# Three changes of order in the turns of a two-layer windowed-attention kernel, and a copy divided between two engines

## The chip, the cores and the metric

The program runs on one core of one Trainium2 chip. The metric is the device time of one execution in microseconds (us). The kernel before takes 1676.08 us (median of 3 runs, 1675.32 to 1677.77).

## The reference

Thirty-two samples of 128 tokens and 128 features go through two residual blocks. The first is a mixture of gated networks followed by a routed mixture of experts; the change does not touch it. The second conditions each sample with one of 64 matrices and then runs two layers of attention and feed-forward, with each sample a sequence of 128. What such a layer computes:

```
h = shift_token(x)                     # lower half of the features from the token before
q, k, v = split(h @ wqkv, 3)           # 8 heads of 64
q = l2norm(q) * qs ; k = l2norm(k) * ksc
q, k = rotary_xpos(q, k)
sim = 8 * q @ k.T, masked to a local window
o = softmax(sim) @ v
x = x + o @ wo
h = layernorm(shift_token(x)) * lg + lb
a, g = split(h @ w1 + b1, 2)           # 341 + 341 columns
x = x + (a * gelu(g)) @ w2 + b2
```

## The kernel before

`mixtures` computes the first block and ends about 894 us into the span. `inner_layers` does the rest. It has one instruction list for each engine, written out by hand, and semaphores between them; no scheduler moves anything. Each list is a loop over *turns* t = 0 to 76. A turn starts the attention of one sample and layer (64 of them: 32 samples, two layers) and carries on those of the turns before: projections of q, k and v of sample n = t; transposes of q and k of sample t-1 (`transpose_qk`); scores of t-2; exponentials of t-3 (`exps`, eight heads, one instruction each); transposes of the probabilities of t-4 (`transpose_p`), their copy to SBUF (`copy_p`, into `pT`) and the product with v (`values`); and for t-5 the transposes of the output, their copy (`copy_o`) and the output projection (`out_proj`).

The feed-forward works on *tiles* of four samples, 16 in all (8 a layer). Tile g has its phases at the turns 9 + 4g + phase, so every turn is of one of four kinds, by what it does to the newest tile:

- **mean turn** (phase 0): TensorE's `mean` ends the turn. `up` 0 and 1 of the tile before run in it too.
- **variance turn** (phase 1): VectorE's `centre` makes `hc`; ScalarE's `square_rows` squares it into `lsq`; TensorE's `variance` (L1340) ends the turn, into bank F. `up` 2 of the tile before runs early in the turn, also into bank F, and VectorE's `product(g-1, 2)` (L1706) reads it there, so `variance` waits for that product (`hm_done`).
- **root turn** (phase 2): ScalarE's `inverse_root` (Ln at L1495, Exp at L1497, each with a table load), VectorE's `scaled` (L1694), ScalarE's `round_rows` (L1502), VectorE's `low_of_rows` (L1699), and `gate` 0 at the end of TensorE's turn. `down` of the tile two before runs between `transpose_p` and `out_proj`.
- **gate turn** (phase 3): the three Gelus on ScalarE (L1541), then a table load and all eight exponentials at the end of ScalarE's turn.

TensorE's order in a turn: projections (L1256 to L1258), `scores` (L1285), `transpose_qk` (L1295), `slot_one` (ups and gates), `transpose_o` (L1304), `transpose_p` (L1313), `slot_two`, `out_proj` (L1320), `values` (L1328), `slot_three` (mean, variance or gate 0). The transposes of q and k, the transposes of the probabilities and the products with v write the same two banks X and X+1, one after the other: `transpose_p` waits for `copy_qk` (L1529, ScalarE), `values` for `copy_p` (L1676, VectorE), the next `transpose_qk` for `normalise_o` (L1644, VectorE).

ScalarE's order before: inverse root or gelu 0, `squares` (L1507), `copy_v` (L1512), three exponentials (L1522), `copy_qk`, one exponential, `copy_o` (L1535), `round_rows`, four exponentials, `square_rows` (L1547), `shift` (L1487, L1488), and in the first seven turns `condition` (L1558). In the gate turn the eight exponentials come last. VectorE: `normalise_o`, `residual` (L1649), `centre` (L1688), `maxima` (L1653), `rotate` (L1664), `sum_squares` (L1670), `scaled`, `copy_p`, `low_of_rows`, products, `add_mask` (L1682). GpSimd normalises q and k (L1199 to L1207) and makes the low parts of the rounded inputs.

Ahead of turn 0, TensorE transposes the mixed rows of tiles 0 and 1 (L1383), VectorE adds them to the state (L1730), and TensorE conditions tile 0 (L1390).

Of the kernel before, what the change touches and what calls it, by code (L numbers as in the profile page):

```python
# [18 lines left out]
ACT = mybir.ActivationFunctionType  # L19
# [18 lines left out]
HEADS, DH, INNER = 8, 64, 512  # L38
# [1003 lines left out]
def inner_layers(nc, a, ctx, xT, zT, xh, cst, wbig, ps, y_rows, y_scattered, sel_loaded, layers_loaded, small):  # L1042
# [3 lines left out]
    def sem(name):  # L1046
        return ctx.enter_context(nc.semaphore(name))
# [14 lines left out]
    rnorm, qkn_ready = sem("rnorm"), sem("qkn_ready")  # L1062
    t_ready, t_copied = sem("t_ready"), sem("t_copied")
    s_mm, mask_done, max_done, exp_done = sem("s_mm"), sem("mask_done"), sem("max_done"), sem("exp_done")
    pt_ready, pt_copied, v_copied = sem("pt_ready"), sem("pt_copied"), sem("v_copied")
    o_ready, recip_done, o_normed = sem("o_ready"), sem("recip_done"), sem("o_normed")
    ot_ready, ot_copied, wo_ready, resid = sem("ot_ready"), sem("ot_copied"), sem("wo_ready"), sem("resid")

# [43 lines left out]
    QK, VO, X, SC, F, F2 = 0, 2, 3, 5, 7, 1  # L1112
# [14 lines left out]
    def in_turn(t, lag):  # L1127

        n = t - lag
        return n if 0 <= n < NS else None  # L1130
# [108 lines left out]
    def _(pe):  # L1239
# [67 lines left out]
        def transpose_p(t, n):  # L1307
            pe.wait_ge(exp_done, n + 1)
            pe.wait_ge(t_copied, min(t - LAG_T + 1, NS))
            at_least(pe, o_normed, n)  # L1310
            for half in range(2):
                for k in range(HALVES):
                    mm = pe.transpose(ps[:, X + half, k * S:(k + 1) * S], prob[:, n % 2, half * HALVES + k, :], ident)  # L1313
            mm.then_inc(pt_ready, 1)

        def out_proj(n):
            pe.wait_ge(ot_copied, n + 1)
# [4 lines left out]
            mm.then_inc(wo_ready, 1)  # L1322

        def values(n):
            pe.wait_ge(pt_copied, n + 1)
            for k in range(HEADS):
                at = k % HALVES * (DH + 1)
                mm = pe.matmul(ps[:, X + k // HALVES, at:at + DH + 1], pT[:, k, :], vst[:, n % RING, head(k), :],  # L1328
                               start=True, stop=True)
            mm.then_inc(o_ready, 1)  # L1330
# [98 lines left out]
                condition(t + 1, F2)  # L1429

        def slot_three(t):
            for phase, do in ((0, mean), (1, variance), (2, lambda g: gate(g, 0))):
                g = tile_in(t, phase)
                if g is not None:
                    if g == 0 and phase == 0:
                        pe.wait_ge(b1_done, 1)
                    do(g)
            g = tile_in(t, 7)
            if g is not None and last_layer(g) >= 0:
                result(t, g)  # L1440
# [2 lines left out]
        pe.matmul(ps[:, F, 0:NB], biases[:, :], onehot[:, :], start=True, stop=True).then_inc(bias_ready, 1)  # L1443
        pe.wait_ge(sel_loaded, 16 * NB)
        transpose_mix(0, 5)
        transpose_mix(1, 6)
        condition(0, 3)
        pe.wait_ge(lo_split, 3)
        pe.wait_ge(const_done, 7)
        pe.wait_ge(bias_done, 1)  # L1450
        for t in range(TURNS):
            n = in_turn(t, 0)
            if n is not None:
                projections(t, n)
            n = in_turn(t, LAG_S)
            if n is not None:
                scores(n)
            n = in_turn(t, LAG_T)
            if n is not None:
                transpose_qk(t, n)  # L1460
            slot_one(t)
            n = in_turn(t, LAG_WO)
            if n is not None:
                transpose_o(t, n)
            n = in_turn(t, LAG_PT)
            if n is not None:
                transpose_p(t, n)
            slot_two(t)
            n = in_turn(t, LAG_WO)
            if n is not None:  # L1470
                out_proj(n)
            n = in_turn(t, LAG_PV)
            if n is not None:
                values(n)
            slot_three(t)

    @block.scalar
    def _(act):
# [36 lines left out]
        def exps(n, heads):  # L1515
            if n is None:
                return
            if heads[0] == 0:
                act.wait_ge(max_done, n + 1)
                at_least(act, pt_ready, n - 1)  # L1520
            for k in heads:
                e = act.activation(prob[:, n % 2, k, :], sm[:, n % 2, k, :], ACT.Exp, bias=nmax[:, n % 2, k:k + 1])  # L1522
            if heads[-1] == HEADS - 1:
                e.then_inc(exp_done, 1)
# [7 lines left out]
        def copy_o(n):  # L1532
            act.wait_ge(ot_ready, n + 1)
            at_least(act, wo_ready, n)
            act.activation(oT[:, :], ps[:, VO, :], ACT.Copy).then_inc(ot_copied, 1)  # L1535

        def gelu(g, c):
            cw = CH[c]
# [41 lines left out]
        for t in range(TURNS):  # L1580
# [13 lines left out]
            if n is not None:  # L1594
                squares(n)
                copy_v(n)
            if g is None:
                exps(e, (0, 1, 2))
            n = in_turn(t, LAG_T)
            if n is not None:  # L1600
                copy_qk(n)
            if g is None:
                exps(e, (3,))
            else:
                gelu(g, 1)
            n = in_turn(t, LAG_WO)
            if n is not None:
                copy_o(n)
            m = tile_in(t, 2)
            if m is not None:  # L1610
                round_rows(m)
            if g is None:
                exps(e, (4, 5, 6, 7))
            m = tile_in(t, 1)
            if m is not None:
                square_rows(m)
            n = in_turn(t, LAG_H)
            if n is not None:
                shift(n)
# [16 lines left out]
    def _(dve):  # L1636
# [34 lines left out]
                .then_inc(ss_sum, 1)  # L1671

        def copy_p(n):
            dve.wait_ge(pt_ready, n + 1)
            at_least(dve, o_ready, n)
            dve.tensor_copy(pT[:, :, :].rearrange("j n i -> j (n i)"), ps[:, X:X + 2, :].rearrange("s n d -> s (n d)"))\  # L1676
                .then_inc(pt_copied, 1)

        def add_mask(n):
            dve.wait_ge(s_mm, n + 1)  # L1680
# [182 lines left out]
```

## Time and profile before

| what | value |
|---|---|
| median of 3 runs | 1676.08 us |
| profiled execution | 1681.98 us, its span 1679.8 us |
| mean granted TensorE clock | 0.974 |
| TensorE matmul busy | 1548.8 us (92%) |
| VectorE, ScalarE, GpSimd busy | 1252.5, 1039.6, 1038.1 us |
| `inner_layers` in the span | about 894 to 1680 us |

The span is what lies between the first and the last instruction of the trace; the time is measured around it, 2.2 us longer. The page's busy share of TensorE is over the ends of matmuls as the profiler models them, so a wait is better read from the timeline, where each row gives the start, the length, and in brackets the idle time before it and what ended it. Weight loads (PEld) are rows of their own.

### The profile page before, as it was taken

What the parts mean: (1) busy time and instruction counts of PE and PEld (TensorE: products, weight loads), DVE (VectorE), ACT (ScalarE), POOL (GpSimd) and SP (SyncE); (2) the same over time, 40 slices, a digit from 0 to 9 for tenths busy, and PEclk for the clock granted to TensorE, in tenths of its full rate; (3) what the DMA queues carried; (4) which work ended last, traced back from release to release, by engine and by line L of the source; (5) the groups of instructions that cost most, each with busy time, mean ns of one, the idle gap of its engine ahead of it and who ended that gap; (6) DMA issues with size and microseconds to landing.
All of it is one profiled execution on the core that took longest, in us unless ns stands there. A gap on an engine that the chain in (4) does not pass through costs nothing. (4 is left out here: it accounts for less than half of the span.)

```text
span 1679.8 us, 26279 instructions
## 1 busy us (share of the span) xinstructions
PE 1548.8 (92%) x8784; PEld 1247.8 (74%) x8784; DVE 1252.5 (75%) x1852; ACT 1039.6 (62%) x1980; POOL 1038.1 (62%) x798
## 2 busy tenths in 40 slices
PE   7999999999999993999994699999999999999986
PEld 5888888888888882777773587777777777787774
DVE  6777777787778774677773777888888888888862
ACT  4555555555555551566662667777777777777763
POOL 4353357534834555366654888877778777887730
PEclk9999999999999997899996999999999999999998
DMA  7435323122321202355552100000000000000000
GB/s 203 179 129 193 106 74 101 59 84 63 101 71 56 79 19 76 106 158 153 161 176 80 32 1 1 1 1 2 1 1 2 1 1 2 7 7 8 8 7 19
DMA packets 93433, 106.23 MB, mean 63 GB/s; under 512 B 12747, under 2 KB 74677, under 8 KB 92021
## 3 DMA queue, kind: packets, MB, share of 16 engines
q1 hardware_dynamic: 80772, 75.59, 14.2%
q0 software_dynamic: 8304, 26.88, 5.0%
q10 hardware_dynamic: 4224, 2.10, 0.5%
q8 instruction: 71, 1.16, 0.3%
q14 instruction: 62, 0.50, 0.1%
HBM read 69.08 MB, written 35.46 MB: 62 GB/s over the span
## 5 line engine op out<-in xcount | busy, mean ns | idle before, releaser
L492 PE MATMUL ps<-xl,whi 128*128 128x512 f32 x898 | 333.6, 401 | 1.7 <-DVE xl L991 1.7
L681 ACT ACTIVATE hh<-ps 128x512 fp32r<-128x512 f32 x288 | 172.5, 599 | 252.2 <-DVE ps L775 252.2
L780 DVE TENSOR_TENSOR hl<-ps,hh 128x512 fp32r<-128x512 f32 x288 | 199.2, 692 | 122.3 <-ACT hh L681 118.0
L492 PE MATMUL ps<-xh,whi 128*128 128x512 f32 x576 | 233.2, 405 | 7.2 <-DVE xl L793 3.6
L419 POOL TENSOR_TENSOR zT<-zT,m_buf 128x512 f32<-128x512 f32 x64 | 82.8, 1294 | 246.7 <-DVE m_buf L786 246.4
L492 PE MATMUL ps<-xh,wlo 128*128 128x512 f32 x576 | 227.7, 395 | 0.0
L775 DVE TENSOR_TENSOR ps<-s_buf,ps 128x512 f32<-128x512 f32 x288 | 199.8, 694 | 28.4 <-PE ps L492 23.4
L1199 POOL TENSOR_TENSOR wbig<-wbig 128x1024 f32<-128x1024 f32 x64 | 151.6, 2369 | 111.9 <-issue 83.7
L492 PEld LDWEIGHTS ps<-xl,whi 128*128 128x128 f32 x898 | 166.9, 190 | 34.1 <-issue 2.1
L1203 POOL TENSOR_TENSOR rr<-ssm,minus_half 128x16 f32<-128x16 f32 x64 | 187.8, 2934 | 5.3
L675 ACT ACTIVATE s_buf<-ps 128x512 f32<-128x512 f32 x288 | 172.3, 598 | 22.6 <-PE ps L492 22.6
L1522 ACT ACTIVATE smp<-smp,nmax 128x128 f32<-128x128 f32 x512 | 166.3, 393 | 7.8 <-DVE nmax L1653 7.3
L492 PE MATMUL ps<-hh,whi 128*128 128x512 f32 x357 | 141.0, 395 | 1.3 <-DVE hl L780 1.3
L492 PE MATMUL ps<-hl,whi 128*128 128x512 f32 x357 | 140.8, 394 | 0.0
L492 PE MATMUL ps<-hh,wlo 128*128 128x512 f32 x357 | 139.6, 391 | 0.0
L438 POOL DMA_INDIRECT y_rows<-m_buf,stage x92 | 89.7, 975 | 72.5 <-DVE m_buf L997 42.9
L492 PEld LDWEIGHTS ps<-xh,whi 128*128 128x128 f32 x576 | 109.0, 189 | 33.6 <-DVE hl L780 6.2
L1328 PE MATMUL ps<-vst,pT 128*128 128x65 f32 x1024 | 124.0, 275 | 8.6 <-DVE pT L1676 8.6
L1664 DVE TENSOR_TENSOR wbig<-ps,tab_c 128x1024 f32<-128x1024 f32 x64 | 78.4, 1224 | 68.0 <-ACT wbig L1507 68.0
L1328 PEld LDWEIGHTS ps<-vst,pT 128*128 128x128 f32 x1024 | 120.1, 193 | 12.0 <-DVE pT L1676 12.0
L492 PEld LDWEIGHTS ps<-xh,wlo 128*128 128x128 f32 x576 | 109.1, 189 | 26.0
L1207 POOL TENSOR_TENSOR qkn<-wbig,rr 128x1024 f32<-128x1024 f32 x64 | 122.3, 1912 | 8.5
(203 smaller groups left out, 3557.8 us busy)
## 6 DMA issues: line engine op xcount, KB each, us to landing
slot_rows<-wbig SPq DMA_DIRECT2D x10, 1690.0 KB, 7.7
wlo<-low_w POOLq DMA_DIRECT2D x23, 704.0 KB, 4.6
stage<-L_cond_Wg SPq DMA_DIRECT2D x32, 256.0 KB, 2.7
stage<-L_cond_Wu SPq DMA_DIRECT2D x32, 256.0 KB, 3.0
stage<-L_cond_Wd SPq DMA_DIRECT2D x32, 256.0 KB, 4.2
stage<-slot_rows SPq DMA_DIRECT2D x23, 260.0 KB, 4.4
low_w<-low SPq DMA_DIRECT2D x16, 256.0 KB, 4.5
zT<-x SPq DMA_DIRECT2D x8, 256.0 KB, 5.7
```

Source lines behind the costliest of these rows:

```text
L419: pool.tensor_tensor(zT[:, tile(t)], zT[:, tile(t)], m_buf[:, n % MR, :], ALU.add).then_inc(acc_done, 1)
L438: pool.indirect_dma_start(y_rows, bass.IndirectOffsetOnAxis(ap=zr[:, i % ZR, q, D:D + 1].bitcast(I32), axis=0), yrow[:, i % 2, q * D:(q + ...
L492: mm = pe.matmul(out, lhs[0:rows, cols], rhs, start=start and k == 0, stop=stop and k == 2)
L675: act.activation(s_buf[:, c % 2, :], ps[:, G[c % 2], :], ACT.Silu).then_inc(s_ready, 1)
L681: act.activation(hh[:, c, :], ps[:, U[c % 2], :], ACT.Copy).then_inc(hi_ready, 1)
L775: dve.tensor_tensor(ps[:, U[c % 2], :], s_buf[:, c % 2, :], ps[:, U[c % 2], :], ALU.mult).then_inc(h_ready, 1)
L780: dve.tensor_tensor(hl[:, c, :], ps[:, U[c % 2], :], hh[:, c, :].bitcast(F32), ALU.subtract).then_inc(lo_ready, 1)
L1199: pool.tensor_tensor(rot[:, :], t1[:, :], t2[:, :], ALU.add).then_inc(radd, 1)
L1203: pool.tensor_tensor(rr[:, :], ssm[:, :], minus_half[:, :], ALU.pow).then_inc(rnorm, 1)
L1207: pool.tensor_tensor(qkn[:, :].rearrange("s (h d) -> s h d", d=DH), rot[:, :].rearrange("s (h d) -> s h d", d=DH), rr[:, :].unsqueeze(2).t ...
L1328: mm = pe.matmul(ps[:, X + k // HALVES, at:at + DH + 1], pT[:, k, :], vst[:, n % RING, head(k), :], start=True, stop=True)
L1522: e = act.activation(prob[:, n % 2, k, :], sm[:, n % 2, k, :], ACT.Exp, bias=nmax[:, n % 2, k:k + 1])
```

## The change

Four things change, all in `inner_layers`:

1. In the root turn, ScalarE runs `copy_qk` ahead of every exponential (before: after three), then two exponentials, and the other six after `round_rows`.
2. In the variance turn, ScalarE squares the rows right after `copy_v`, and TensorE runs `variance` between `out_proj` and `values`, not behind `values`.
3. TensorE conditions tile 0 ahead of the transposes of tile 1's mixed rows.
4. The copy of the transposed probabilities is divided: heads 0 to 3 (bank X) by ScalarE behind `copy_o`, heads 4 to 7 (bank X+1) by VectorE where the whole copy stood. There are two semaphores for each direction, and `values` waits for the second half between head 3 and head 4.

```diff
-    pt_ready, pt_copied, v_copied = sem("pt_ready"), sem("pt_copied"), sem("v_copied")
+    pt_ready = [sem("pt_ready0"), sem("pt_ready1")]
+    pt_copied, v_copied = [sem("pt_copied0"), sem("pt_copied1")], sem("v_copied")
...
-            mm.then_inc(pt_ready, 1)
+                mm.then_inc(pt_ready[half], 1)
...
         def values(n):
-            pe.wait_ge(pt_copied, n + 1)
             for k in range(HEADS):
+                if k % HALVES == 0:
+                    pe.wait_ge(pt_copied[k // HALVES], n + 1)
...
-            for phase, do in ((0, mean), (1, variance), (2, lambda g: gate(g, 0))):
+            for phase, do in ((0, mean), (2, lambda g: gate(g, 0))):
...
         transpose_mix(0, 5)
+        condition(0, 3)
         transpose_mix(1, 6)
-        condition(0, 3)
...
                 out_proj(n)
+            if tile_in(t, 1) is not None:
+                variance(tile_in(t, 1))
...
-                at_least(act, pt_ready, n - 1)
+                at_least(act, pt_ready[1], n - 1)
...
+        def copy_p(n):
+            act.wait_ge(pt_ready[0], n + 1)
+            at_least(act, o_ready, n)
+            act.activation(pT[:, 0:HALVES, :].rearrange("j n i -> j (n i)"), ps[:, X, :], ACT.Copy)\
+                .then_inc(pt_copied[0], 1)
...
                 copy_v(n)
-            if g is None:
+            k = tile_in(t, 1)
+            if k is not None:
+                square_rows(k)
+            if g is None and m is None:
                 exps(e, (0, 1, 2))
...
-                exps(e, (3,))
+                exps(e, (0, 1) if m is not None else (3,))
...
-            m = tile_in(t, 2)
+            n = in_turn(t, LAG_PT)
+            if n is not None:
+                copy_p(n)
             if m is not None:
                 round_rows(m)
             if g is None:
-                exps(e, (4, 5, 6, 7))
-            m = tile_in(t, 1)
-            if m is not None:
-                square_rows(m)
+                exps(e, (2, 3, 4, 5, 6, 7) if m is not None else (4, 5, 6, 7))
...
         def copy_p(n):
-            dve.wait_ge(pt_ready, n + 1)
+            dve.wait_ge(pt_ready[1], n + 1)
             at_least(dve, o_ready, n)
-            dve.tensor_copy(pT[:, :, :].rearrange("j n i -> j (n i)"), ps[:, X:X + 2, :].rearrange("s n d -> s (n d)"))\
-                .then_inc(pt_copied, 1)
+            dve.tensor_copy(pT[:, HALVES:HEADS, :].rearrange("j n i -> j (n i)"), ps[:, X + 1, :])\
+                .then_inc(pt_copied[1], 1)
```

How the rows move on TensorE in a variance turn of layer 1, from the last projection on; before (L1320 is `out_proj`, L1328 `values`, L1340 `variance`):

```order
L1285 MATMUL ps<-qkT 128x128 x8
L1295 MATMUL ps<-cst,qkn 128x128 x8
L1263 MATMUL ps<-gh,wh 85x512
L1264 MATMUL ps<-gh,xh 85x512
L1265 MATMUL ps<-gw,wh 85x512
L1304 MATMUL ps<-cst,on 128x128 x4
L1313 MATMUL ps<-cst,smp 128x128 x8
L1320 MATMUL ps<-oT,wbig 128x128 x4
L1328 MATMUL ps<-vst,pT 128x65 x8
L1340 MATMUL ps<-wbig,ones_d 128x512
L1256 MATMUL ps<-wh,sh 128x512
```

The same place after the change, where the lines are numbered one or two higher (L1321 `out_proj`, L1342 `variance`, L1330 `values`):

```order
L1286 MATMUL ps<-qkT 128x128 x8
L1296 MATMUL ps<-cst,qkn 128x128 x8
L1264 MATMUL ps<-gh,wh 85x512
L1265 MATMUL ps<-gh,xh 85x512
L1266 MATMUL ps<-gw,wh 85x512
L1305 MATMUL ps<-cst,on 128x128 x4
L1314 MATMUL ps<-cst,smp 128x128 x8
L1321 MATMUL ps<-oT,wbig 128x128 x4
L1342 MATMUL ps<-wbig,ones_d 128x512
L1330 MATMUL ps<-vst,pT 128x65 x8
L1257 MATMUL ps<-wh,sh 128x512
```

The variance has moved ahead of the products with v, so the next turn's projections follow those directly.

ScalarE in the root turn, from Exp of the inverse root to the shift; before (`qkT` is `copy_qk`, `oT` is `copy_o`, `gh` is `round_rows`, `smp` are exponentials):

```order
L1497 ACTIVATE ps<-ps 128x512
L1507 ACTIVATE wbig<-ps 128x1024
L1512 ACTIVATE vst<-ps 128x8x64
L1522 ACTIVATE smp<-smp,nmax 128x128 x3
L1529 ACTIVATE qkT<-ps 128x1024
L1522 ACTIVATE smp<-smp,nmax 128x128
L1535 ACTIVATE oT<-ps 128x512
L1502 ACTIVATE gh<-ps 128x512
L1522 ACTIVATE smp<-smp,nmax 128x128 x4
L1487 ACTIVATE sh<-zT 64x128
```

The same place after the change (`pT` is ScalarE's half of the copy of the probabilities):

```order
L1501 ACTIVATE ps<-ps 128x512
L1511 ACTIVATE wbig<-ps 128x1024
L1516 ACTIVATE vst<-ps 128x8x64
L1533 ACTIVATE qkT<-ps 128x1024
L1526 ACTIVATE smp<-smp,nmax 128x128 x2
L1539 ACTIVATE oT<-ps 128x512
L1544 ACTIVATE pT<-ps 128x512
L1506 ACTIVATE gh<-ps 128x512
L1526 ACTIVATE smp<-smp,nmax 128x128 x6
L1491 ACTIVATE sh<-zT 64x128
```

`copy_qk` now follows `copy_v` at once, and six exponentials instead of four stand behind `round_rows`.

## Rows read from the trace of the kernel before

**Rows 1.** The page's first part: busy us, share and instructions of each engine.

```profile
PE 1548.8 (92%) x8784; PEld 1247.8 (74%) x8784; DVE 1252.5 (75%) x1852; ACT 1039.6 (62%) x1980; POOL 1038.1 (62%) x798
```

**Rows 2.** Windows: start:end, length, busy us of each engine, PEclk, DMA share, GB/s.

```profile
1032.00:1037.00 5.00, 5.00 (x22) 3.78 (x22) 2.39 (x5) 3.19 (x4) 4.54 (x5) 0.66 0.00 0
...
1109.00:1433.00 324.00, 310.98 (x2213) 251.84 (x2213) 268.46 (x346) 240.41 (x490) 252.60 (x191) 1.00 0.01 1
```

**Rows 3.** Waits of TensorE, 880 to 1680 us: us in total, times, longest.

```profile
PE ps L1313 <- issue: 19.3, 19, 1.2
...
PE ps L1328 <- DVE pT L1676: 8.6, 18, 1.2
```

**Rows 4.** Timeline, a variance turn: start, us, engine, line, [idle before <- releaser].

```profile
1232.58 0.68 DVE L1688 TENSOR_TENSOR hc<-h,ps 128x512 f32<-128x512 f32 x1
...
1236.39 1.03 ACT L1529 ACTIVATE qkT<-ps 128x1024 f32<-128x1024 f32 x1 [0.29 <-PE ps L1295]
...
1238.42 1.06 PE L1320 MATMUL ps<-oT,wbig 128*128 128x128 f32 x8
1238.62 1.22 DVE L1676 COPY pT<-ps 128x1024 f32<-128x1024 f32 x1 [0.44 <-PE ps L1313]
1239.25 0.62 ACT L1547 ACTIVATE wbig<-hc 128x512 f32<-128x512 f32 x1
...
1239.76 0.74 DVE L1706 SCALAR_TENSOR_TENSOR hm<-ps,b1e,gl 85x512 f32<-85x512 f32 x1
...
1239.89 1.86 PEld L1328 LDWEIGHTS ps<-vst,pT 128*128 128x128 f32 x16 [0.61 <-DVE pT L1676]
...
1242.85 0.66 ACT L1495 ACTIVATE ps<-ps,eps 128x512 f32<-128x512 f32 x1 [1.14 <-PE ps L1340]
```

**Rows 5.** Timeline, the root turn that follows.

```profile
1245.43 1.02 ACT L1507 ACTIVATE wbig<-ps 128x1024 f32<-128x1024 f32 x1
...
1245.91 1.09 PE L1295 MATMUL ps<-cst,qkn 128*128 128x128 f32 x8
...
1246.82 0.98 ACT L1522 ACTIVATE smp<-smp,nmax 128x128 f32<-128x128 f32 x3
...
1247.70 1.02 ACT L1529 ACTIVATE qkT<-ps 128x1024 f32<-128x1024 f32 x1
...
1248.82 1.06 PE L1313 MATMUL ps<-cst,smp 128*128 128x128 f32 x8 [1.15 <-issue]
```

**Rows 6.** Timeline, turn 6, with no feed-forward in it.

```profile
970.73 1.09 PE L1295 MATMUL ps<-cst,qkn 128*128 128x128 f32 x8
...
972.98 1.06 PE L1313 MATMUL ps<-cst,smp 128*128 128x128 f32 x8 [0.72 <-issue]
```

**Rows 7.** Timeline, `values` in turns 7 and 11.

```profile
985.42 2.00 PE L1328 MATMUL ps<-vst,pT 128*128 128x65 f32 x16 [0.42 <-DVE pT L1676]
...
1027.96 1.06 PE L1320 MATMUL ps<-oT,wbig 128*128 128x128 f32 x8
...
1030.24 2.00 PE L1328 MATMUL ps<-vst,pT 128*128 128x65 f32 x16 [1.22 <-DVE pT L1676]
```

**Rows 8.** Timeline, ScalarE from a gate turn into the mean turn.

```profile
1261.54 0.60 ACT L1535 ACTIVATE oT<-ps 128x512 f32<-128x512 f32 x1
...
1262.02 0.30 ACT L1487 ACTIVATE sh<-zT 64x128 fp32r<-64x128 f32 x1
...
1262.97 0.68 ACT L1541 ACTIVATE gl<-ps,b1e 85x512 f32<-85x512 f32 x1 [0.32 <-PE ps L1265]
...
1269.89 1.03 ACT L1529 ACTIVATE qkT<-ps 128x1024 f32<-128x1024 f32 x1 [0.20 <-PE ps L1295]
```

**Rows 9.** Timeline, ahead of turn 0.

```profile
900.89 0.68 DVE L1730 TENSOR_TENSOR xT<-xT,ps 128x512 f32<-128x512 f32 x1
...
901.94 1.53 PE L1390 MATMUL ps<-xT,xh 128*128 128x128 f32 x8
```

**Rows 10.** Timeline, second and third bank of the projections in a gate turn.

```profile
1256.82 0.39 PE L1258 MATMUL ps<-wh,sl 128*128 128x512 f32 x1
...
1257.05 0.39 PE L1256 MATMUL ps<-wh,sh 128*128 128x512 f32 x1
```

## The prediction

> **What bounds the kernel now.** I read the page's first part, then the windows, TensorE's waits, and then the timeline of one tile. The page puts TensorE at 92% of the span, VectorE at 75%, ScalarE at 62% [rows 1]. In the dense stretch of the layers the windows give TensorE 310.98 of 324 us at a granted clock of 1.00 [rows 2]: its own instruction list is the bound there, and only what it stands still for can be won. The waits name two lines: the transposes of the probabilities (L1313), 19.3 us in 19 waits, and the products with v (L1328), 8.6 us in 18 [rows 3]. Both come once a tile, the first in the root turn (1.15 us at L1313 [rows 5]), the second in the variance turn (0.61 us ahead of L1328's weight load [rows 4]); 13 tiles have both turns in the dense stretch, the others lie at the start and the end. The change aims at these two waits. For each I ask what is late next.
>
> **Root turn.** The transposes of the probabilities wait for `copy_qk`, whose row ends 0.10 us before they start [rows 5]. ScalarE is late there, because the inverse root (two table loads) pushes `squares` to 1245.43 and three exponentials of 0.98 us stand ahead of the copy. What is possible without a late ScalarE is seen in turn 6: 2.25 us from the first transpose of q and k to the first of the probabilities (972.98 - 970.73), 0.72 of it still idle [rows 6]. Here it is 2.91 (1248.82 - 1245.91) [rows 5]. With the exponentials behind the copy, ScalarE ends `copy_v` before the q and k transposes are ready, so the floor of 2.25 is reached: **-0.66 us a tile**, not the whole 1.15. The two exponentials, `copy_o` and ScalarE's half copy then fit before VectorE's `scaled`; six exponentials (some 1.9 us at 0.98 for three) come behind `round_rows`, so `shift` ends about 0.6 later than now, but gelu 0 of the next turn waits for TensorE's gate and covers it. If that cover were gone the 0.6 would go into the next turn's `squares`.
>
> **Variance turn.** `variance` now fills the place where `values` waited 0.61. But it writes bank F, and has to wait for VectorE's `product(g-1, 2)`, which stands behind VectorE's copy [rows 4]. Half a copy: by half the elements 0.61 us, by the nearest 512-wide row (`centre`) 0.68; I take 0.68, less the 0.08 by which the whole copy's end overlaps the product's start (1238.62 + 1.22 against 1239.76), so 0.60. The product then ends at 1238.62 + 0.60 + 0.74 = 1239.96, and a TensorE wait ends 0.04 later, as now with the copy: 1240.00. That is a wait in the old one's place, 0.11 later than 1239.89. On top, `square_rows` (0.62) now stands ahead of the exponentials and `copy_qk`, where ScalarE has 0.29 idle [rows 4]. Neighbours on ScalarE start closer than their length, 0.48 apart for a row of 0.60 (1261.54 to 1262.02 [rows 8]); so the copy comes between 0 and 0.33 late, I take 0.15, and it moves the whole chain. Together **+0.26 a tile** (0.11 to 0.44). What the earlier variance does win, Ln of the inverse root starting before 1242.85, where it now waits 1.14 for TensorE, only makes sure of the floor in the root turn.
>
> **The divided copy elsewhere.** ScalarE gets 64 more instructions like `copy_o`, 0.60 long, 0.48 start to start. VectorE loses 64 times about 0.6 and has no wait of TensorE to give but those above. In the gate turn ScalarE's tail is tight: `shift`, gelu 2 (0.32 idle ahead of it), a table load, eight exponentials, the next `squares`, and then `copy_qk` with 0.20 idle [rows 8]. 0.48 against these two idles, 0.52 in all, just fits; I put 0.05 a tile there, with bounds 0 and 0.28. In mean turns the extra copy lies ahead of four exponentials that nobody waits for in that turn. Of the wait between heads 3 and 4, met early: in the projections a wait for the residual, met, stands between banks, and the matmuls on both sides start 0.23 apart as everywhere [rows 10]. So I count nothing, with 0.1 a turn (a wait just met, rows 5) as the bound above.
>
> **Dense tiles:** 13 x (-0.66 + 0.26 + 0.05) = **-4.6 us**, bounds -7.1 (13 x -0.55) and +0.8 (13 x 0.06).
>
> **Start.** Tile 0's conditioning starts at 901.94 and needs an addition that ends at 901.57 [rows 9]: 0.1 for the earlier start, at most 0.37. Turns 4 to 6 end on ScalarE's `condition`, on which the next turn's projections wait, so the extra copy there costs some 0.13 in each: +0.4 (0 to 1.4). Turns 7 and 9 lose the wait for the copy, 0.42 by the page's modelled ends and 0.6 by weight loads [rows 7, 4]: -1.2. Turn 10, the first variance turn, has no older product to wait for, so the variance fills the gap: -0.5. Turn 11 gets the root turn's -0.66, and its `values` wait of 1.22 [rows 7] drops to some 0.2, because `scaled` and half a copy come sooner: -1.0. Sum -0.1 + 0.4 - 1.2 - 0.5 - 0.66 - 1.0 = **-3.1 us** (-4 to -1.5).
>
> **Clock.** Right after those waits of turn 11 the granted clock is 0.66 for 5 us in which TensorE never stands still, between its two levels of 1.2 and 2.4 GHz; the dense stretch stands at 1.00 with 1.15 us of waiting in every tile [rows 2, 5]. Turn 11 after the change waits about as little as a turn of the dense stretch, so I take the dip as gone: 5.00 x 0.34 = **-1.7 us** (0 if it stays). The Trainium skill, TensorE: Matmul & The Clock Gate, section HAM oscillation, says that idle spells between groups of matmuls bring the half clock back; by that rule too the dip goes with the waits.
>
> **Tail.** The last samples hang on chains over several engines; ScalarE has idle time there, and the copy is halved, but the gates stay behind `values`: 0 (-0.9 to +0.3).
>
> **Sum.** -4.6 - 3.1 - 1.7 = -9.4 us. The profiled execution took 1681.98 us, 5.9 above the median of the runs; the same 9.4 off the median 1676.08 gives **1666.7 us**.
>
> **Rivals.**
> *The old waits come back on ScalarE.* If the extra instructions cost their full lengths, the variance turn costs 0.44, the mean turn 0.15, and the dense tiles give 13 x -0.07 = -0.9; with half of the start (-1.5) and the dip staying, -2.4: 1673.7 us, no difference that can be told (about 0.2%, or 3.4 us). For it: 0.29 and 0.20 idle are small. Against: the rows' starts lie 0.1 closer than their lengths. Chance 0.17.
> *ScalarE's half is the slow one.* ScalarE is held in the gate turn by a copy that takes far longer than VectorE's half. At three times 0.61, 1.83 us, less the 0.52 of idle, `squares` and `copy_qk` of every mean turn come 1.3 late, 13 x 1.3 = 17 us, against the 9.4: 1683.6 us, slower. It decides from about 0.52 + 0.98 = 1.5 us for the half. Against: `copy_o`, of the same shape, takes 0.60 [rows 8]. Chance 0.06. The Trainium skill, ScalarE: Activation LUTs, section Rules for kernel authors, does send plain arithmetic to VectorE, up to about three times faster; its figure is for bf16, and here fp32 leaves PSUM at 0.60 for 512 on ScalarE and 1.22 for 1024 on VectorE [rows 8, 4].
> *The change does less than it says.* The floor of the root turn is not reached, because `squares` stays late behind two table loads, and the variance's new wait is all that is left: 13 x +0.2, with the start, about 0: 1675.6 us. Against: Ln's 1.14 us of waiting in the variance turn is there to be won [rows 4]. Chance 0.07.
>
> **How the numbers follow.** My case has 0.70, and lies between 1662 (all bounds below) and 1671; without the clock's part it is 1668.4. Faster by over 0.2% has my case and a little of the first rival, 0.76; within 0.2% 0.17; slower 0.07. The range, 1661 to 1674, takes in my case, 1 us below it for the scatter of the runs (1675.32 to 1677.77), and the first rival's figure and leaves out the slow half copy and most of the third.
>
> **What would show it.** In the changed profile the root turn should show 2.25 us between the transposes of q and k and those of the probabilities, with about 0.7 idle left at L1314; in the variance turn `variance` should wait some 0.7 us on VectorE's product, and `values` nothing; `copy_qk` in mean turns should have lost its 0.20 of idle and start when it did; four turns of the dense stretch should together take 0.2 to 0.6 less; the half copies should take about 0.6 each; and the granted clock of turn 12 should be 1.00. I am wrong if the variance waits longer than 1 us, if `copy_qk` comes later than now in mean turns, or if gaps open between heads 3 and 4.

## The result, and the profile after

The changed kernel takes **1672.64 us** (median of 10 runs, 1669.42 to 1675.69). In the same comparison the kernel before takes 1677.83 us (10 runs, 1675.32 to 1682.46). The ratio is 0.9967, with a 95% interval of 0.9956 to 0.9977: faster by 5.5 us (3.9 to 7.4 by the interval), about 0.3%. The prediction said 1666.7 us. The profiled execution took 1672.13 us, its span 1670.4 us.

The page's first part, for [rows 1]:

```profile
PE 1547.4 (93%) x8784; PEld 1247.1 (75%) x8784; DVE 1221.5 (73%) x1852; ACT 1071.1 (64%) x2044; POOL 1038.8 (62%) x798
```

VectorE has lost 31.0 us and ScalarE has gained 31.5, with 64 instructions more. TensorE's work is the same; only what it stands still for can have changed.

Windows of the changed kernel: 5 us from just ahead of turn 12 (1027.71), and the dense stretch, for [rows 2]:

```profile
1027.00:1032.00 5.00, 4.85 (x37) 3.85 (x36) 3.76 (x6) 4.39 (x8) 4.62 (x4) 1.00 0.00 0
1109.00:1433.00 324.00, 312.42 (x2239) 254.31 (x2240) 256.49 (x346) 257.03 (x523) 255.47 (x193) 1.00 0.00 1
```

The granted clock of turn 12 is 1.00, where [rows 2] had 0.66. TensorE is busy 312.42 us of the 324, against 310.98.

Waits of TensorE in the changed kernel, 880 to 1671 us, for [rows 3] (us in total, times, longest):

```profile
PE ps L1314 <- issue: 15.5, 25, 1.5
...
PE ps L1342 <- DVE hm L1718: 9.2, 14, 1.0
...
PE ps L1296 <- POOL qkn L1208: 4.8, 7, 1.5
```

The wait for the copy of the probabilities (8.6 us) is gone from the list. In its place stands `variance` (L1342), which waits 9.2 us in 14 turns for VectorE's product. `transpose_qk` (L1296) waits for GpSimd about as much as before (there 4.9 us in 5 waits), but no longer in the same turns: three of these waits, 0.15, 0.29 and 0.65 us, now stand in the turns 12 to 14, where the profile of the kernel before has one, 0.20 in turn 14.

Timeline of the changed kernel, a variance turn and the root turn behind it, for [rows 4, 5]:

```profile
1231.08 0.60 ACT L1544 ACTIVATE pT<-ps 128x512 f32<-128x512 f32 x1
...
1231.32 1.06 PE L1321 MATMUL ps<-oT,wbig 128*128 128x128 f32 x8
1231.52 0.69 DVE L1688 COPY pT<-ps 128x512 f32<-128x512 f32 x1 [0.56 <-PE ps L1314]
...
1232.13 0.74 DVE L1718 SCALAR_TENSOR_TENSOR hm<-ps,b1e,gl 85x512 f32<-85x512 f32 x1
...
1233.01 1.10 PE L1342 MATMUL ps<-wbig,ones_d 128*128 128x512 f32 x2 [0.64 <-DVE hm L1718]
...
1233.94 1.90 PE L1330 MATMUL ps<-vst,pT 128*128 128x65 f32 x16
...
1234.68 0.66 ACT L1499 ACTIVATE ps<-ps,eps 128x512 f32<-128x512 f32 x1
...
1237.32 1.02 ACT L1511 ACTIVATE wbig<-ps 128x1024 f32<-128x1024 f32 x1
...
1239.04 1.09 PE L1296 MATMUL ps<-cst,qkn 128*128 128x128 f32 x8
...
1240.17 1.02 ACT L1533 ACTIVATE qkT<-ps 128x1024 f32<-128x1024 f32 x1 [1.34 <-PE ps L1296]
...
1241.30 1.06 PE L1314 MATMUL ps<-cst,smp 128*128 128x128 f32 x8 [0.72 <-issue]
```

The root turn stands at its floor: 1241.30 - 1239.04 = 2.26, as in [rows 6], 0.72 of it idle. `copy_qk` stands ready 1.34 us before the transposes that it copies are done: ScalarE is no longer late. In the variance turn the two half copies take 0.60 (ScalarE) and 0.69 (VectorE), the product ends at 1232.13 + 0.74 = 1232.87, and `variance` waits 0.64 for it. Ln no longer waits.

What a turn costs is read from the starts of the second projection matmul (L1258 after, L1257 before), the first of three in each turn. Timeline of the changed kernel, turns 28 to 32:

```profile
1204.46 0.40 PE L1258 MATMUL ps<-wl,sh 128*128 128x512 f32 x1
...
1214.29 0.39 PE L1258 MATMUL ps<-wl,sh 128*128 128x512 f32 x1
...
1225.00 0.39 PE L1258 MATMUL ps<-wl,sh 128*128 128x512 f32 x1
...
1235.96 0.39 PE L1258 MATMUL ps<-wl,sh 128*128 128x512 f32 x1
...
1248.38 0.40 PE L1258 MATMUL ps<-xh,sh 128*128 128x512 f32 x1
```

A gate, a mean, a variance and a root turn: 9.83, 10.71, 10.96 and 12.42. The same differences, middle values over the dense tiles, for every kernel of this study (us):

| kernel | gate | mean | variance | root | sum |
|---|---|---|---|---|---|
| before | 9.81 | 10.71 | 10.65 | 13.02 | 44.20 |
| after | 9.79 | 10.72 | 10.96 | 12.42 | 43.88 |
| root order alone | 9.81 | 10.71 | 10.65 | 12.37 | 43.54 |
| divided copy alone | 9.80 | 10.71 | 9.97 | 13.16 | 43.64 |
| earlier variance alone | 9.80 | 10.71 | 11.49 | 12.42 | 44.42 |
| after, variance put back | 9.80 | 10.71 | 9.96 | 12.52 | 42.99 |
| after, product ahead | 9.82 | 10.70 | 10.09 | 12.42 | 43.03 |
| the last, with low parts later, tile 0 back | 9.80 | 10.72 | 10.09 | 12.41 | 43.02 |
| that, with `down` ahead | 9.78 | 10.72 | 10.09 | 13.07 | 43.66 |

And the span from the first transposes of the mixed rows (L1383, L1385 after) to the end, by turns, as the mean of three traces of the kernel before and two of the changed one. The last column sorts the terms of the prediction into these stretches:

| stretch | before | after | measured | predicted |
|---|---|---|---|---|
| mixed rows to turn 0 | 7.92 | 7.99 | +0.07 | -0.1 |
| turns 0 to 3 | 38.77 | 38.69 | -0.1 | 0 |
| turns 4 to 7 | 41.95 | 41.81 | -0.1 | -0.2 |
| turns 8 to 10 | 33.61 | 32.67 | -0.9 | -1.1 |
| turns 11 to 13 | 33.56 | 31.24 | -2.3 | -3.3 |
| turns 14 to 62 | 543.01 | 539.87 | -3.1 | -3.9 |
| turn 63 to the end | 81.56 | 81.74 | +0.2 | -0.7 |
| sum | 780.4 | 774.0 | -6.4 | -9.3 |

(-9.3 is the prediction's -9.4 before rounding.) So the traces show 6.4 of the 9.4 us that were forecast, and the times 5.5 by the ratio or 5.2 from median to median.

### The profile page after: what moved, and what is told of

Read it like the earlier page. It is cut to its first block and busy times, and to the rows that moved or that the text cites. A ratio compares the mean times of both kernels' runs of the same rounds, so it can differ in the third digit from the quotient of the medians.

```text
span 1670.4 us, 26406 instructions
## 1 busy us (share of the span) xinstructions
PE 1547.4 (93%) x8784; PEld 1247.1 (75%) x8784; DVE 1221.5 (73%) x1852; ACT 1071.1 (64%) x2044; POOL 1038.8 (62%) x798
## 5 line engine op out<-in xcount | busy, mean ns | idle before, releaser
L1330 PEld LDWEIGHTS ps<-vst,pT 128*128 128x128 f32 x1024 | 121.3, 193 | 7.2 <-issue 7.2
L390 POOL TENSOR_TENSOR wlo<-stage,whi 128x1536 fp32r<-128x1536 f32 x35 | 122.9, 3511 | 2.8
L1330 PE MATMUL ps<-vst,pT 128*128 128x65 f32 x1024 | 122.0, 272 | 0.0
```

The source lines that it names most:

```text
L390: pool.tensor_tensor(lo, src, hi.bitcast(F32), ALU.subtract).then_inc(w_ready, 1)
```

## The experiments

Each of the first three makes one part of the change alone, on the kernel before.

**Root order alone.**

```diff
-            if g is None:
+            if g is None and m is None:
                 exps(e, (0, 1, 2))
...
-                exps(e, (3,))
+                exps(e, (0, 1) if m is not None else (3,))
...
-                exps(e, (4, 5, 6, 7))
+                exps(e, (2, 3, 4, 5, 6, 7) if m is not None else (4, 5, 6, 7))
```

> The order of the exponentials in the root turn alone, on the kernel before. Theory (each part acts by itself, and the floor of 2.25 us from the transposes of q and k to those of the probabilities only needs copy_qk ahead of the exponentials): ScalarE's copy_v ends about when the transposes are ready even with Ln where it was, so the root turn falls from 13.03 to about 12.4 us, the three others stay, 13 tiles x -0.65 and turn 11 give -9 us: 1669 against 1678. Rival (the floor also needs the earlier variance, so that squares come sooner): the root turn falls by 0.2 or less, and the total by 3 us at most.

Measured 1671.4 us, ratio 0.9958 (0.9943 to 0.9974) to 1677.75. The root turn falls to 12.37 and no other turn of the dense tiles moves. Of the 9 us that were expected, 6.4 came: the turns 14 to 62 and the tail win 10 in the trace, but the start is 4 longer, 2 of it in the turns 11 to 13. Turn 11 takes 13.59, against 11.92 to 12.29 in three profiles of the kernel before. Timeline of this kernel, the root turn:

```profile
1245.54 1.02 ACT L1507 ACTIVATE wbig<-ps 128x1024 f32<-128x1024 f32 x1
...
1246.03 1.09 PE L1295 MATMUL ps<-cst,qkn 128*128 128x128 f32 x8
...
1247.16 1.02 ACT L1529 ACTIVATE qkT<-ps 128x1024 f32<-128x1024 f32 x1
...
1248.28 1.07 PE L1313 MATMUL ps<-cst,smp 128*128 128x128 f32 x8 [0.50 <-issue]
```

`squares` is as late as in [rows 5], yet 1248.28 - 1246.03 is 2.25: `copy_v` ends at 1247.05, in time for the copy. The floor needs neither the earlier variance nor the divided copy.

**Divided copy alone.**

```diff
-            mm.then_inc(pt_ready, 1)
+                mm.then_inc(pt_ready[half], 1)
...
+        def copy_p(n):
+            act.wait_ge(pt_ready[0], n + 1)
...
-            dve.tensor_copy(pT[:, :, :].rearrange("j n i -> j (n i)"), ps[:, X:X + 2, :].rearrange("s n d -> s (n d)"))\
+            dve.tensor_copy(pT[:, HALVES:HEADS, :].rearrange("j n i -> j (n i)"), ps[:, X + 1, :])\
```

> The divided copy alone, on the kernel before. Theory: the wait ahead of values in the variance turn (0.61 us) goes, that turn falls from 10.66 to about 10.05, the mean turn stays within 0.05 of 10.71, the root turn stays at 13.0; 13 x -0.6 and 2 us at the start give -9 us. Rival (ScalarE's extra 0.48 us a turn is what eats the gain): the mean or the gate turn grows by 0.2 or more, and the total gains 4 us or less.

Measured 1667.41 us, ratio 0.9940 (0.9924 to 0.9957): this part alone gains about 10 us. Timeline of this kernel, a variance turn:

```profile
1229.82 1.06 PE L1321 MATMUL ps<-oT,wbig 128*128 128x128 f32 x8
...
1230.71 1.90 PE L1330 MATMUL ps<-vst,pT 128*128 128x65 f32 x16
```

`values` follows `out_proj` at once, without a wait, and the variance turn loses 0.68, about the 0.61 of waiting in [rows 4]. In the root turn `squares` starts 0.14 later, behind ScalarE's extra copy, and the turn is 0.14 longer; gate and mean turns pay nothing.

**Earlier variance alone.**

```diff
-            for phase, do in ((0, mean), (1, variance), (2, lambda g: gate(g, 0))):
+            for phase, do in ((0, mean), (2, lambda g: gate(g, 0))):
...
+            if tile_in(t, 1) is not None:
+                variance(tile_in(t, 1))
...
+            k = tile_in(t, 1)
+            if k is not None:
+                square_rows(k)
```

> The earlier variance alone, on the kernel before, so that the product it waits for stands behind the whole copy. Theory (variance waits for VectorE's product in bank F): the wait ahead of variance is about 1.3 us, the variance turn grows from 10.66 to about 11.4, the root turn falls by 0.6 because Ln runs sooner; the total stays within 2 us of before. Rival (the wait is for the squared rows, not for the product): the variance turn stays at 10.7 and the total gains 8 us.

Measured 1679.9 us, ratio 1.0014 (1.0000 to 1.0028): nothing gained, by the interval up to 0.3% lost. Timeline of this kernel, the variance turn:

```profile
1235.67 1.23 DVE L1678 COPY pT<-ps 128x1024 f32<-128x1024 f32 x1 [0.56 <-PE ps L1313]
...
1236.81 0.74 DVE L1708 SCALAR_TENSOR_TENSOR hm<-ps,b1e,gl 85x512 f32<-85x512 f32 x1
...
1237.69 1.10 PE L1340 MATMUL ps<-wbig,ones_d 128*128 128x512 f32 x2 [1.17 <-DVE hm L1708]
```

The variance waits 1.17 for the product, which stands behind a whole copy, and its turn grows by 0.84; the root turn, which gets its rows sooner, gives 0.60 of that back.

**The change with the variance put back** (the reverse of the last diff, on the changed kernel; the rival that the root turn's floor needs the earlier variance is what this run tells apart).

```diff
-            for phase, do in ((0, mean), (2, lambda g: gate(g, 0))):
+            for phase, do in ((0, mean), (1, variance), (2, lambda g: gate(g, 0))):
...
-            if tile_in(t, 1) is not None:
-                variance(tile_in(t, 1))
...
-            k = tile_in(t, 1)
-            if k is not None:
-                square_rows(k)
...
+            k = tile_in(t, 1)
+            if k is not None:
+                square_rows(k)
```

> The changed kernel with the variance and the squares of the rows back at their old places; the other three parts stay. Theory (the earlier variance takes back what the divided copy wins, because of the product in bank F): the variance turn is about 10.05 instead of 10.96 and the root turn 12.4 as in the changed kernel, so 13 x -0.9 us: 12 us below the changed kernel, 1661. Rival (the earlier variance is needed for the root turn's floor): the root turn goes back to 13.0, and the total stays within 4 us of the changed kernel.

Measured 1657.98 us, ratio 0.9886 (0.9866 to 0.9906). Timeline of this kernel, a variance turn and the root turn behind it:

```profile
1228.81 1.06 PE L1321 MATMUL ps<-oT,wbig 128*128 128x128 f32 x8
...
1229.62 0.74 DVE L1716 SCALAR_TENSOR_TENSOR hm<-ps,b1e,gl 85x512 f32<-85x512 f32 x1
1229.70 1.90 PE L1330 MATMUL ps<-vst,pT 128*128 128x65 f32 x16
...
1231.44 1.08 PE L1342 MATMUL ps<-wbig,ones_d 128*128 128x512 f32 x2
...
1237.87 1.07 PE L1314 MATMUL ps<-cst,smp 128*128 128x128 f32 x8 [0.36 <-issue]
```

With the half copies `values` follows `out_proj` at once (1229.70, 0.89 behind it, no bracket), and `variance` behind it meets a product that has long ended at 1230.36. The root turn costs 0.10 more than in the changed kernel. So the moved variance costs 1.00 - 0.10 = 0.9 us a tile, and the rival falls. The whole kernel is 14.7 us faster than the changed one, not 12: the turns 14 to 62 give 11.7, as expected, and the tail 3.0, most of it by TensorE's clock (below).

**The change with the product ahead of VectorE's half copy.**

```diff
+            g = tile_in(t, 5)
+            if g is not None:
+                product(g, 2)
             n = in_turn(t, LAG_PT)
...
-            g = tile_in(t, 5)
-            if g is not None:
-                product(g, 2)
             n = in_turn(t, LAG_S)
```

> The changed kernel with VectorE's product of the tile before (c = 2) ahead of VectorE's half of the copy; the earlier variance stays. Theory (variance waits 0.64 us for that product because it stands behind the half copy): the wait goes, values now wait for VectorE's half instead, which comes 0.7 us later but is only needed behind variance and four heads; the variance turn falls from 10.96 to about 10.3, and the total by 13 x 0.65 = 8 us below the changed kernel, to 1664. Rival (the variance is held by something else, the squared rows or bank F's reader on another engine): the variance turn stays at 10.9 and the total too.

Measured 1659.99 us, ratio 0.9897 (0.9882 to 0.9912). Timeline of this kernel, the variance turn:

```profile
1228.21 0.74 DVE L1718 SCALAR_TENSOR_TENSOR hm<-ps,b1e,gl 85x512 f32<-85x512 f32 x1
...
1228.65 1.06 PE L1321 MATMUL ps<-oT,wbig 128*128 128x128 f32 x8
1228.87 0.68 DVE L1688 COPY pT<-ps 128x512 f32<-128x512 f32 x1
1229.54 1.02 PE L1342 MATMUL ps<-wbig,ones_d 128*128 128x512 f32 x2
...
1230.40 1.90 PE L1330 MATMUL ps<-vst,pT 128*128 128x65 f32 x16
```

Both waits are gone. The variance starts 0.89 behind `out_proj`, against 1233.01 - 1231.32 = 1.69 in the changed kernel, and the turn is 0.87 shorter. In the dense tiles the variance's cost is thus this one wait, not its place: with the variance put back the tile's sum is the same within 0.04 (43.03 and 42.99).

**The change with GpSimd's low parts of the weights later.** In the turns 12 to 14 of the changed kernel `transpose_qk` waits for GpSimd's `qkn`, and the low parts (one 1.29 us subtraction each, L1191) run there.

```diff
-            if NT <= t < NT + len(SPLITS):
-                low_part(t - NT)
+            if t in LOW_TURNS:
+                low_part(LOW_TURNS.index(t))
...
+LOW_TURNS = (8, 9, 15, 19, 23, 27, 31)
```

> The changed kernel with five of GpSimd's seven low parts of weights moved from the turns 10 to 14 to the root turns 15, 19, 23, 27 and 31. Theory (what the start wins is given back to GpSimd, whose low parts make the normalised q and k late in turns 12 to 14): the waits of TensorE on GpSimd there (0.15, 0.29 and 0.65 us) go, turns 13 and 14 fall by 0.3 and 0.6, and the total by 1 us. Rival (those turns are held by other work): they stay at 11.06 and 11.56. The moved parts cost nothing in root turns, which stay at 12.42.

Measured 1670.88 us, ratio 0.9956 (0.9942 to 0.9970). The interval overlaps that of the change itself, so the times do not show a gain. Turn 14 falls from 11.56 to 10.95, as expected; turn 13 stays at 11.07, against expectation: it waits 0.30 for `qkn`, against 0.29 in the changed kernel. So the low parts are behind the 0.65 of waiting in turn 14, and not behind the waits of the turns 12 and 13; what makes GpSimd late there stays open.

**Both kernels profiled again**, with no edit, to tell what belongs to a kernel from what belongs to one execution.

> The kernel before once more, unchanged, for a second profile. Theory (the start, turns 0 to 12, differs from execution to execution by more than the terms that were put there): the dense turns repeat within 0.03 us each, and the sum of turns 0 to 12 differs from the first profile's by 1 us or more, with the clock's dip in another turn or gone. Rival: it repeats within 0.3 us, dip included, and the start's terms can be read from one profile.

> The changed kernel once more, unchanged, for a second profile. Theory as for the kernel before: dense turns within 0.03 us, turns 0 to 12 different by 1 us or more, turn 5's late maxima gone or in another turn. Rival: the start repeats within 0.3 us, with the wait of 1.52 us in turn 5.

> The kernel before a third time, for a third profile of its start. Theory (the half clock of turns 11 and 12 in the first profile belongs to that execution, not to the kernel's order): turn 12 is near 9.8 us as in the second profile, or the dip is in another turn; turns 0 to 10 differ from both others by some tenths to 1 us. Rival: turns 11 and 12 read 12.28 and 11.02 as in the first.

They took 1682.9, 1672.81 and 1676.26 us. The changed kernel repeats: the stretches of the table from turn 8 on agree within 0.06 us. The start does not: the turns 0 to 12 together took 137.2, 137.8 and 136.3 us in the three profiles of the kernel before, and 133.9 and 132.9 in the two of the changed one; 1 us or more between two profiles was expected. The dip of the clock in the kernel before does not: windows of 5 us from the start of turn 12, in the second and in the third profile of it, one after the other:

```profile
1034.82:1039.82 5.00, 5.00 (x39) 4.06 (x38) 3.55 (x6) 4.20 (x5) 3.95 (x4) 1.00 0.00 0
```

```profile
1028.36:1033.36 5.00, 5.00 (x32) 3.93 (x31) 2.69 (x3) 3.34 (x4) 3.59 (x4) 0.74 0.00 0
```

The first profile has 0.74 in the same window. In the second, turn 12 takes 9.80 and not 11.02, but turns 13 and 14 take 10.96 and 11.36 and not 10.70 and 10.93: the faster TensorE runs into GpSimd, for which `transpose_qk` waits 0.18 and 0.64 there, against 0.20 in turn 14 alone in the first profile. Turns 11 to 14 together take 44.93, 44.04 and 44.90 us. So the execution without the dip is 0.9 shorter here, not by the 1.7 of the clock alone.

**The best of these together**: the product ahead, the low parts later, and tile 0 conditioned behind the transposes of tile 1 as before.

```diff
         transpose_mix(0, 5)
-        condition(0, 3)
         transpose_mix(1, 6)
+        condition(0, 3)
```

> The changed kernel with VectorE's product ahead of its half copy, the five low parts in later root turns, and tile 0 conditioned behind the transposes of tile 1 as before. Theory (the product gives 13 x 0.87 us as measured; the low parts give turn 14's 0.6 us and no more; conditioning behind the transposes gives back the 0.2 us that it takes longer behind a wait): 1659 us, within 2 us of the kernel with the product alone. Rival (moved parts and order of the start matter for more): 1656 or less.

Measured 1658.9 us (1656.81 to 1662.33), ratio 0.9880 (0.9860 to 0.9900), where 1659 was expected. That is about 0.9% better than the change. The variance put back (0.9886) and the product ahead alone (0.9897) are as fast; the intervals do not tell the three apart.

**That one with `down` ahead of the transposes of the probabilities in root turns**, to fill the 0.72 that are left idle at the floor.

```diff
+            early = tile_in(t, 6) is not None
+            if early:
+                slot_two(t)
...
-            slot_two(t)
+            if not early:
+                slot_two(t)
```

> The kernel of the run before it in this list, with the down projection (6 matmuls, 2.6 us) ahead of the transposes of the probabilities in root turns, where TensorE idles 0.72 us for copy_qk. Theory (the idle time is there because nothing independent stands in that place; the down projection only needs rotate to have read its bank, which ends about 0.4 us after the transposes of the output): the idle falls to about 0.45, the root turn from 12.42 to about 12.0, 13 x -0.4 = -5 us: 1654. Rival (values then wait for the two half copies, which nothing covers any more between the transposes and out_proj): the root turn stays at 12.4 or grows.

Measured 1668.03 us, ratio 0.9938 (0.9917 to 0.9958), about 9 us worse than without it. Timeline of this kernel, the root turn:

```profile
1281.90 0.60 PE L1306 MATMUL ps<-cst,on 128*128 128x128 f32 x4
...
1283.60 2.85 PE L1370 MATMUL ps<-hm,wbig 128*128 128x512 f32 x6 [1.10 <-DVE wbig L1681]
...
1286.29 1.04 PE L1315 MATMUL ps<-cst,smp 128*128 128x128 f32 x8
...
1286.92 0.60 ACT L1549 ACTIVATE pT<-ps 128x512 f32<-128x512 f32 x1 [2.73 <-PE ps L1315]
...
1287.16 1.06 PE L1322 MATMUL ps<-oT,wbig 128*128 128x128 f32 x8
...
1288.05 1.90 PE L1331 MATMUL ps<-vst,pT 128*128 128x65 f32 x16
```

The theory failed at `rotate`: `down` waits 1.10 for it (L1681), in place of the 0.72, which is 0.38 of the 0.66 that the root turn grew. The rival's figure came (13.07), but not by its reason: `values` follows `out_proj` without a wait. ScalarE's half copy and all behind it start late, 2.73 idle for the late transposes, and the next turn's projections begin some 0.1 later behind the gate; what makes the rest of the 0.66 is not shown.

## Why the prediction was partly right

The measured 1672.64 us lies outside the prediction's own case (1662 to 1671). The two waits were priced nearly right; the terms that failed are the clock's -1.7 in the start and the tail, with what turn 63 was to give there.

**Right: the root turn.** -0.66 a tile was forecast, -0.60 measured (13.02 to 12.42), by the floor of 2.25. The root order alone makes it too, 0.65.

**Right in size, but not seen through: the variance turn.** +0.26 was forecast, +0.31 measured, with a wait of 0.64 on the product where some 0.7 was forecast. The squares of the rows on ScalarE make about 0.11 of the +0.31 (the transposes of the probabilities start 5.41 us into the turn, 5.30 before), where 0.15 was taken. But the sum only set the variance's wait against the old wait of `values`; it did not ask what the divided copy does by itself. By itself it takes that 0.61 away, and the moved variance then puts a wait back. The root order and the divided copy alone give -0.66 and -0.56 a tile, together -1.21 (42.99): they add up. The variance on top of both costs 0.89.

**Right: the divided copy on ScalarE.** 0.60 and 0.69 per half. Gate and mean turns did not move (0.05 forecast, -0.02 and +0.01 measured), `copy_qk` of the mean turn has lost its 0.20 of idle and starts 4.21 us into the turn as before, and no gap opened between heads 3 and 4. The dense tiles together gave -0.32 each where -0.35 was forecast: 13 of them -4.2, against -4.6. None of the three rivals came. That the time lies near the first one's 1673.7 is chance: it had the dense tiles at -0.07 each.

**Wrong: the clock's -1.7, and with it turns 11 to 14.** The step "I take the dip as gone: 5.00 x 0.34" turned TensorE's lost clock straight into time. The dip did go, in both profiles of the changed kernel. But it is in only two of three profiles of the kernel before, and where it is absent turns 11 to 14 are only 0.9 shorter, because `transpose_qk` then waits for GpSimd. The same waits stand in turns 12, 13 and 14 of the changed kernel. Its timeline, TensorE alone:

```profile
1030.98 1.09 PE L1296 MATMUL ps<-cst,qkn 128*128 128x128 f32 x8 [0.15 <-POOL qkn L1208]
...
1041.20 1.09 PE L1296 MATMUL ps<-cst,qkn 128*128 128x128 f32 x8 [0.29 <-POOL qkn L1208]
...
1052.59 1.10 PE L1296 MATMUL ps<-cst,qkn 128*128 128x128 f32 x8 [0.65 <-POOL qkn L1208]
```

Turns 11 to 14 went from a mean of 44.62 to 42.80, -1.8, where the prediction's terms for them (-0.66 - 1.0 - 1.7, and +0.05 and +0.26 for the mean and the variance turn) make -3.05. That is the largest part, 1.2 of the 2.9 that are missing in the table. The other terms held: against the profile without the dip they make -1.35, and 42.80 - 44.04 is -1.24. So the end of the dip was worth 0.9 where there was a dip, and nothing in the execution that had none. The clock's loss is the most that its end can give back; what the engine that feeds TensorE cannot follow comes off it, and the prediction took nothing off.

**Wrong: the tail's 0 and turn 63's root.** -0.66 was counted for the root turn 63, +0.2 measured for all from turn 63 on. Early in the tail `values` stands behind the later variance, so the residual is late. Timeline of the changed kernel, where the same transposes waited 0.40 before:

```profile
1626.56 0.63 PE L1305 MATMUL ps<-cst,on 128*128 128x128 f32 x4 [1.31 <-DVE zT L1661]
```

The 0.91 more (1.31 - 0.40) is about what is missing there (0.66 + 0.18 = 0.84). Here it is the variance's place that costs: with the product ahead the same transposes still wait 1.31, with the variance put back 0.40.

The tails of the other kernels lie between 78.7 and 81.8, and the granted clock sorts them. Windows of 10 us from one and the same `gate` matmul, 62.3 us behind the start of turn 63, in the changed kernel and in that with the variance put back, one after the other:

```profile
1650.98:1660.98 10.00, 8.44 (x21) 5.47 (x22) 1.79 (x3) 3.18 (x5) 0.00 (x0) 0.53 0.09 26
```

```profile
1640.40:1650.40 10.00, 7.19 (x25) 3.95 (x26) 2.81 (x4) 3.18 (x5) 0.00 (x0) 1.00 0.09 27
```

In all profiles of the kernels before and after the clock stands at 0.51 to 0.54 there, near the half level, and the tail takes 81.4 to 81.8 us. Where it is 0.83 (four other kernels) the tail takes 79.3 to 80.5, where it is 1.00 (two) 78.7 and 79.2. So up to 3 us of what some of these kernels win over the change come from the clock in the tail; they have one profile each, and why it stays up in them is open. The turns 15 to 62, at 1.00 in every profile, are the cleaner measure.

**Small: tile 0.** -0.1 was forecast, +0.07 measured. The conditioning does start earlier, as soon as its addition is done, but it is longer: 2.08 and 2.07 us in two traces, against 1.53 [rows 9], 1.91 and 1.92 in three of the kernel before. Timeline of the changed kernel, and its window over the same stretch:

```profile
898.11 2.08 PE L1392 MATMUL ps<-xT,xh 128*128 128x128 f32 x8 [1.19 <-DVE xT L1742]
```

```profile
898.11:900.20 2.09, 2.09 (x10) 2.09 (x11) 0.00 (x0) 0.00 (x0) 0.00 (x0) 0.50 0.62 168
```

The granted clock is 0.50 all through it, the half level. In the kernel before, TensorE transposed tile 1's rows in that time instead of waiting 1.19 for the addition, and the clock averaged 0.68 over the conditioning behind them (901.94 to 903.47). With the old order back, in the best of these together, it takes 1.81. The order is worth nothing either way: from the mixed rows to turn 0 the five profiles with the new order take 7.7 to 8.1 us, the eight with the old one 7.8 to 8.2.

The rest of the start agreed: -0.9 in turns 8 to 10 where -1.1 was forecast. The turns 0 to 3 differ between executions of the same kernel by up to 2.1 us and the turns 4 to 7 by up to 1.0, so nothing small can be read there.

**The base.** The median of 3 runs that the sum was taken from, 1676.08, lies 1.75 below that of 10, 1677.83; from there the same -9.4 would have given 1668.4.

## What to carry to other kernels

Where one edit removes a wait and another moves work into the place of that wait, price each alone first: here the root order and the divided copy gave 1.21 us a tile, and the moved variance, whose bank had to be drained first, took 0.89 of it back. Work that is moved to an earlier place brings its own wait along, and the cure is to order the engine that it waits for (the product ahead of the copy, some 12 us in all, 0.85 a tile) and not the engine that waits. A lost clock was only worth what the next engine in line could follow, 0.9 of 1.7 us: look for the feeder's slack behind it before the whole dip is booked, and profile twice to see whether the dip is there at all.

## What the runs showed of the hardware that was not expected

**The dip is not decided by the kernel alone.** Three profiles of the same kernel have the same waits in turn 11, 1.15 at L1313 and 1.22 or 1.23 at L1328, and two of them dip (0.74 in the window) and one does not (1.00). With the root order alone the first of the two waits is 0.51 and the second 1.65, and that profile dips too, behind the second. The divided copy alone keeps the first wait (1.15), has no second, and does not dip. A window from the end of the second wait in the kernel with the root order alone:

```profile
1031.60:1036.60 5.00, 5.00 (x22) 4.52 (x23) 3.74 (x6) 2.37 (x8) 4.70 (x3) 0.59 0.00 0
```

The Trainium skill, TensorE: Matmul & The Clock Gate, section HAM oscillation, has idle spells between groups of matmuls bring the half clock back. The traces agree as far as that no profile of the changed kernel, which has neither of these waits at that length, dips there; why the same waits dip only sometimes, no run here explains.

**A VectorE addition that is released beside GpSimd's `qkn` took up to 2.40 us and not 0.69.** In the first profile of the changed kernel turn 5 waits 1.52 at L1314, which the second does not repeat. Timeline of the first:

```profile
954.72 1.90 POOL L1208 TENSOR_TENSOR qkn<-wbig,rr 128x1024 f32<-128x1024 f32 x1
...
954.97 2.20 DVE L1737 TENSOR_TENSOR mix<-room 128x512 f32<-128x512 f32 x1 [0.71 <-DMA room<-y_rows]
```

The addition of two operands in SBUF takes 0.68 to 0.69 elsewhere. Here it was released 0.25 us into GpSimd's instruction, a multiplication, and ended at 957.17, 0.55 behind its end at 956.62. It is no accident: in the 13 profiles, 21 of these additions were released inside a `qkn`, and all ended 0.54 to 0.56 behind its end. Where the addition started first or together with it, it kept its 0.69 and `qkn` took up to 2.45 instead of 1.90. Beside GpSimd's power (`rr`), which is longer (2.93), no addition slowed. The Trainium skill, SBUF — State Buffer, section SBUF: two separate sides, says that VectorE with two SBUF inputs and a GpSimd operation that reads SBUF exclude each other for whole instructions; by that rule the addition waited out GpSimd's instruction, and the row agrees.
